# Writing out the loop over the sequences in a two-layer token tower

## The chip, the cores and the metric

One core of one Trainium2 chip. The metric is the device time of one execution in microseconds, from program start to end on that core; it includes about 2 us that lie outside the span of the profiled instructions. Engines are named as in the profile: PE (TensorE matmuls), PEld (its weight loads), DVE (VectorE), ACT (ScalarE), POOL (GpSimd) and SP (SyncE, which issues most DMAs).

## The reference

Input: 8 sequences of 1024 token ids. The model width is 64, and each stage adds to the running value h:

```
h = tanh(concat(emb1[id // 128], emb2[id % 128]) @ W.T + b)      # embedding
h = h + softmax(n(h) n(h)^T / 8) n(h)                            # attention, within a sequence
h = h + gate * (gelu(n(h) W1 + b1) Wd[e] + bd[e])                # best of 8 experts, hidden 256
h = h + ssm(n(h))                                                # 64 -> 128, silu, 5-tap convolution,
                                                                 # silu, decaying scan, 128 -> 64
h = h + sum of the best 2 of 64 experts, hidden 128, relu        # routed experts
```

n() is a layernorm without weights, taken anew ahead of each stage. The output is h, 8 x 1024 x 64, in fp32.

## The kernel before, in words

Everything up to the logits of the last stage runs per sequence: 1024 tokens in T = 8 tiles of 128 tokens on the partitions. Two sequences are in work at a time, in two sets of buffers chosen by the sequence number's parity. `unit(q)` on each engine does the front of sequence q (attention, then the stage with 8 experts) and the back of sequence q-1 (`ssm_in`, convolution, scan, `ssm_out`, router logits), interleaved by hand; with `pre` it also embeds sequence q+1 (`one_hot`, `embedding`, `tanh`, `first_rows`). Each engine has its own program of these units, written in the same order, and they meet by counted semaphores.

The order is: unit(0) without a back; units 1 to 6; `route(0)`, which sorts the tokens of sequences 0 to 3 by their experts (line 1185 on DVE, 839 on PE, 611 on ACT); unit(7) without `pre`; unit(8), the back of sequence 7 alone; `route(1)`. GpSimd scatters each half's rows into expert order once DVE has their places (line 499). Then comes the stage with 64 experts, a pipeline over groups of four blocks with its own hardware loop (`pipeline`, line 322), which gathers by GpSimd (line 511) and adds at the end.

Units 0, 7 and 8 are written out. Units 1 to 6 are a hardware loop of three turns on PE (line 859), ACT (line 626) and DVE (line 928, in `looped`), each turn an odd and an even unit. There a sequence is `Group(i, n)` with the loop's register i: the number is 2i + n, and every value that a semaphore is waited for is worked out in registers by `count` (line 269), `of_parity` (line 273) and `__add__` (line 266). With i None they are constants.

On DVE nearly every instruction is passed through `step` (line 907) or `lagging` (line 915), which make it raise `dve_step` and then wait for that semaphore to reach the number of steps made so far: a constant outside the loop, `base[0] + at[0]` with base[0] = i * 294 inside it. `all_done` (line 912) is the same wait alone.

What DVE does in a unit stands at line 1150. At its head: `layernorm` of h of the other parity (line 990) and `split(2)` (line 1016), whose results PE transposes for ssm_in. `split` raises `xn_ready` at lines 1021 and 1023. Then `context(q, 0)` (line 1030), `convolution` (line 1088, behind ACT's silu of line 571), `context(q, 1)`, `scan` (line 1099), a second layernorm and split, `add_ssm` (line 1106) with a third, `logits`, `expert_gate`, `select` in two parts with `first_rows` of the next sequence between them, `add_experts`; in even units `top_two` (line 1124) comes ahead of the convolution for one sequence and at the unit's end for the next.

What PE does stands at line 808: transposes of q (line 664), then `attention` (line 726), in which `beside(7)` is the transposes of the previous sequence for `ssm_in` and `beside(8)` is `ssm_in` itself (line 781); then `ssm_out`, the hidden layer with the router between its parts, the embedding of the next sequence, the rest of the expert layer and the bias product.

`add_ssm` writes h_all, whose second half (sequences 4 to 7) is until then the landing place of the last stage's weights, which GpSimd splits in three parts each (lines 477 to 489, semaphore `split_step`, 20 steps). In the loop its wait is for 2, 11 and 20 steps in turns 0, 1 and 2.

Of the kernel before, what the change touches and what calls it, by code (L numbers as in the profile page):

```python
# [30 lines left out]
SEQS, SEQ = 8, 1024  # L31
T = SEQ // P
HALVES = 2
TH = SEQS * T // HALVES
# [6 lines left out]
EX = 64  # L41
# [11 lines left out]
PARTS = 3  # L53
EX_BITS = 6
STAGE_E = 16
# [4 lines left out]
def lm_tower(nc, a, out):  # L60
    ctx = ExitStack()
    with ctx:
# [3 lines left out]
        def sem(name):  # L66
            return ctx.enter_context(nc.semaphore(name))
# [177 lines left out]
        w1_loaded, w1_split, b2_loaded, split_step = sem("w1_loaded"), sem("w1_split"), sem("b2_loaded"), sem("split_step")  # L245
# [4 lines left out]
        SJ = 2 * T  # L250
        LAST = SEQS - 1
        HALF = T // 2
        UNIT_LOOPS = SEQS // 2 - 1

        def row(v):
            return v.rearrange("(a n) -> a n", a=1)
# [29 lines left out]
        def parity(g):  # L286
            return g.n % 2
# [230 lines left out]
        def _(act):  # L518
# [8 lines left out]
            def evacuate(q, stage):  # L527
                s = parity(q)
                for k in range(TURNED[stage]):
                    act.wait_ge(tr_ready[stage], q.count(TURNED[stage], k + 1))  # L530
                    if stage == 0:
                        dst, src = (xt, xt_high, xt_low)[k][s][:, :], trp[turn_bank(k)][:, :].bitcast(F16)
                    else:
                        dst, src = xt[s][:, k * 512:(k + 1) * 512], trp[turn_bank(k)][:, :].bitcast(F16)[:, 0:512]
                    act.activation(dst, src, ACT.Copy).then_inc(xt_ready[stage], 1)  # L535
# [6 lines left out]
            def exponentials(q, first, last, earlier=True):  # L542
                for i in range(first, last):
                    act.wait_ge(s_ready, q.count(SJ, i + 1))
                    if i >= 4 or earlier:
                        act.wait_ge(pv_done, q.count(SJ, i - 3))

                    act.activation(ering[:, i % 4, :], wide[i % 4][:, :], ACT.Exp, scale=D ** -0.5).then_inc(exp_done, 1)  # L548
# [19 lines left out]
            def silu1(q):  # L568
                for g in range(2):
                    act.wait_ge(u_ready, q.count(2, g + 1))  # L570
                    act.activation(up[:, parity(q), pad + g * 512:pad + (g + 1) * 512], trp[g][:, :], ACT.Silu,
                                   bias=ssm_col[:, 0:1]).then_inc(silu1_done, 1)

            def silu2(q):
                s = parity(q)
                act.wait_ge(conv_done, q + 1)
                act.activation(ysilu[s], yconv[s], ACT.Silu, bias=ssm_bn[:, 1:2], scale=ssm_bn[:, 0:1]).then_inc(silu2_done, 1)

            def save_rows(q):
                act.activation(xn_all[:, q.tiles(), :], xs[parity(q)][:, :, 1:3, :].rearrange("p t k d -> p t (k d)"),  # L580
                               ACT.Copy).then_inc(xn_saved, 1)

            def unit(q, front=True, back=True, pre=True):
                prev = q.before()
                if front:
                    evacuate(q, 0)
                    exponentials(q, 0, SSM_AT + 3, earlier=back)
                if back:
                    evacuate(prev, 2)
                if front:  # L590
                    exponentials(q, SSM_AT + 3, SSM_AT + 4, earlier=back)
                if back:
                    silu1(prev)
                if front:
                    exponentials(q, SSM_AT + 4, 2 * T, earlier=back)
                if back:
                    silu2(prev)
                if front:
                    evacuate(q, 1)
                    gelu(q)  # L600
                if back:
                    evacuate(prev, 3)
                    save_rows(prev)
                if front:
                    gate_exp(q)
                if pre:
                    tanh(q.after())
                if front:
                    selection(q)
# [13 lines left out]
            tanh(Group(None, 0))  # L623
            unit(Group(None, 0), back=False)
            act.wait_ge(zero_stored, 16 * HALVES * ZEROS)
            with act.Fori(0, UNIT_LOOPS) as i:
                unit(Group(i, 1))
                unit(Group(i, 2))
            route(0)
            unit(Group(None, LAST), pre=False)  # L630
            unit(Group(None, SEQS), front=False, pre=False)
# [15 lines left out]
        def _(pe):  # L647
# [160 lines left out]
            def unit(q, front=True, back=True, pre=True):  # L808
                prev = q.before()
                if front:  # L810
                    transposes(q, 0)
                    xt_there(q, 0)

                    def beside(i):
                        if back and i == SSM_AT:
                            transposes(prev, 2)
                        if back and i == SSM_AT + 1:
                            ssm_in(prev)

                    attention(q, back, beside)  # L820
                elif back:
                    transposes(prev, 2)
                    ssm_in(prev)
                if back:
                    ssm_out(prev)
                if front:
                    hidden_layer(q, back)
                elif back:
                    router(prev)
                if pre:  # L830
                    if back:
                        pe.wait_ge(logits_read, prev + 1)
                    embedding(q.after())
                if front:
                    expert_layer(q, range(4, T))
                    selection_turned(q)
                    expert_biases(q)
# [18 lines left out]

            embedding(Group(None, 0))
            unit(Group(None, 0), back=False)
            with pe.Fori(0, UNIT_LOOPS) as i:
                unit(Group(i, 1))  # L860
                unit(Group(i, 2))
            route(0)
            pe.wait_ge(expert_ready, 1)
            unit(Group(None, LAST), pre=False)
# [37 lines left out]
        def _(dve):  # L902
# [23 lines left out]
            def looped(n, per, body):  # L926
                start = at[0]
                with dve.Fori(0, n) as it:
                    base[0] = it * per
                    body(it)  # L930
                    base[0] = None
                assert at[0] - start == per, at[0] - start
                at[0] = start + n * per
# [51 lines left out]
            def bc(ap, shape):  # L985
                return ap.to_broadcast(shape)
# [119 lines left out]
            def add_ssm(q):  # L1106
                s = parity(q)
                dve.wait_ge(mout_ready, q + 1)
                if q.i is not None:
                    done = EX // STAGE_E * (2 * PARTS - 1)  # L1110
                    dve.wait_ge(split_step, q.i * (done // 2 - 1) + (done - 2 * (done // 2 - 1)))
                step(dve.tensor_tensor(h[s][:, :, :], outp[s][:, :].rearrange("p (t d) -> p t d", d=D), h[s][:, :, :], ALU.add))
                step(dve.tensor_tensor(h_all[:, q.tiles(), :], h[s][:, :, :], bc(ssm_b2[:, :].unsqueeze(1), SH), ALU.add))
                layernorm(h_all[:, q.tiles(), :], s)
                split(3, s)
# [34 lines left out]
            def unit(q, front=True, back=True, pre=True):  # L1150
                prev, s = q.before(), parity(q)
                if back:
                    layernorm(h[1 - s][:, :, :], 1 - s)
                    split(2, 1 - s)
                if front:
                    context(q, 0)
                if back and s == 0:
                    top_two(prev.before())
                if back:
                    convolution(prev)  # L1160
                if front:
                    context(q, 1)
                if back:
                    scan(prev)
                if front:
                    layernorm(h[s][:, :, :], s)
                    split(1, s)
                if back:
                    add_ssm(prev)
                if pre:  # L1170
                    one_hot(q.after())
                if back:
                    logits(prev)
                if front:
                    expert_gate(q)
                    select(q, range(4))
                if pre:
                    first_rows(q.after())
                if front:
                    select(q, range(4, T))  # L1180
                    add_experts(q)
                if back and s == 0:
                    top_two(prev)
# [61 lines left out]
            first_rows(Group(None, 0))  # L1245
            unit(Group(None, 0), back=False)

            def two_units(i):
                unit(Group(i, 1))
                unit(Group(i, 2))  # L1250

            looped(UNIT_LOOPS, DVE_MAIN, two_units)
            route(0)
            for s in range(2):
                step(dve.memset(up[:, s, 0:pad], 0.0))
# [33 lines left out]

DVE_MAIN = 294


# [17 lines left out]
```

## Time and profile before

| what | us |
|---|---|
| median of 3 runs | 1067.49 (1066.09 to 1068.19) |
| the profiled execution, its time | 1068.32 |
| the profiled execution, its span | 1066.4 |
| first turn of the loop ends on DVE (branch at L928) | 291.4 |
| third turn ends | 584.8 |
| mean granted PE clock, share of full | 0.729 |

The span is the time from the first to the last instruction of the profile. A row of a timeline has start and duration in us, engine, line, operation, tiles and shapes; in brackets stands how long the engine was idle before it and what ended that. "issue" there means that nothing in the profile explains the wait. "DVEq" is a semaphore instruction of DVE's sequencer. In a window row the numbers are the window, its length, busy us and count for PE, PEld, DVE, ACT and POOL, the granted PE clock, the DMA share and GB/s.

### The profile page before, as it was taken

To read this page: it belongs to the slowest core of one execution; us is meant where nothing else is said; L and a number is where in the kernel's file an instruction comes from. 1 tells how busy PE (TensorE), PEld (TensorE's weight loads), DVE (VectorE), ACT (ScalarE), POOL (GpSimd) and SP (SyncE) were. 2 spreads that over 40 slices of the span, in tenths; PEclk is the share of its full clock that TensorE was granted. 3 is DMA by queue.
4 is the path that set the end of the run, shared out by engine and by line. 5 is a ranking of instruction groups with operands and counts; after the bars stand their busy time and mean duration, and the time that the engine had idled before them with its cause. 6 is when DMAs were issued, how large, how long until landed. Compare 5 with 4: busy or idle time off the path is not lost. (4 is left out here: it accounts for less than half of the span.)

```text
span 1066.4 us, 16485 instructions
## 1 busy us (share of the span) xinstructions
PE 725.2 (68%) x4499; PEld 546.4 (51%) x4502; DVE 639.2 (60%) x1760; ACT 313.0 (29%) x600; POOL 311.6 (29%) x290
## 2 busy tenths in 40 slices
PE   0556478898969889788984588534399979993000
PEld 0443256476556565565762166221398969893000
DVE  4345988787867887687879777856721111115111
ACT  0222044263343352442630244112133323331000
POOL 0045550000000000000000057740277537733774
PEclk9977767997987889879978587855556565656555
DMA  2953400100001000000010000010133334432111
GB/s 55 377 103 69 68 3 1 21 2 21 1 0 20 0 0 20 1 0 0 0 79 0 1 17 24 26 34 0 26 106 106 108 83 105 109 99 79 36 34 38
DMA packets 80753, 49.93 MB, mean 47 GB/s; under 512 B 54592, under 2 KB 73408, under 8 KB 79552
## 3 DMA queue, kind: packets, MB, share of 16 engines
q1 hardware_dynamic: 72512, 40.99, 14.6%
q0 software_dynamic: 8192, 8.40, 2.9%
q8 instruction: 17, 0.28, 0.1%
q14 instruction: 32, 0.26, 0.1%
HBM read 17.87 MB, written 23.10 MB: 38 GB/s over the span
## 5 line engine op out<-in xcount | busy, mean ns | idle before, releaser
L499 POOL DMA_INDIRECT xs_dram<-xn_all,x_rows x128 | 128.4, 1003 | 568.2 <-DVEq L1228 529.8
L721 PEld LDWEIGHTS outp<-xn,ering 128*128 128x128 f32 x1024 | 141.7, 205 | 23.2 <-issue 5.0
L1274 DVE TENSOR_TENSOR ering<-outp,idx_all 128x64 f32<-128x64 f32 x256 | 40.3, 218 | 163.4 <-PE outp L894 163.0
L721 PE MATMUL outp<-xn,ering 128*128 128x65 f32 x1024 | 136.1, 282 | 1.1 <-ACT ering L548 0.6
L894 PE MATMUL outp<-moe_w,ht 128*128 x512 | 114.8, 401 | 16.3 <-DVEq L1264 8.3
L765 PE MATMUL wide<-ffn_wd,ht 128*128 128x512 f32 x256 | 122.2, 629 | 0.0
L894 PEld LDWEIGHTS outp<-moe_w,ht 128*128 128x128 f32 x512 | 106.5, 308 | 24.0 <-issue 23.9
L639 ACT ACTIVATE ht<-wide,moe_b 128x128 f32<-128x128 f32 x256 | 73.0, 368 | 150.0 <-PE wide L688 146.3
L688 PE MATMUL wide<-ering,moe_w 128*128 128x128 f16 x768 | 96.2, 300 | 10.9 <-DVEq L1221 5.1
L535 ACT ACTIVATE xt<-trp 128x512 f16<-128x512 f16 (+1 forms) x56 | 34.2, 656 | 230.0 <-PE trp L677 230.0
L677 PE MATMUL trp<-ident,xs 128*128 128x128 f16 x384 | 37.9, 264 | 93.3 <-DVEq L1021 58.4
L548 ACT ACTIVATE ering<-wide 128x512 f32<-128x512 f32 x128 | 75.1, 597 | 72.1 <-PE wide L711 72.0
L688 PEld LDWEIGHTS wide<-ering,moe_w 128*128 x768 | 87.6, 146 | 16.7 <-issue 12.6
L677 PEld LDWEIGHTS trp<-ident,xs 128*128 128x128 f16 x384 | 30.8, 119 | 101.7 <-issue 101.6
L511 POOL DMA_INDIRECT idx_all<-ys_dram,y_rows x64 | 64.1, 1002 | 46.6 <-DMA ys_dram<-ering 27.4
L765 PEld LDWEIGHTS wide<-ffn_wd,ht 128*128 128x128 f32 x256 | 49.4, 200 | 54.4 <-issue 54.1
L511 POOL DMA_INDIRECT xn_all<-ys_dram,y_rows x64 | 60.4, 944 | 39.9 <-DMA ys_dram<-ering 20.7
L792 PE MATMUL outp<-ssm_w2bc,gst 128*128 128x64 f32 x128 | 41.1, 425 | 36.9 <-DVEq L1104 36.9
L1071 DVE TENSOR_REDUCE xca<-gst 128x64 f32<-128x512 f32 x64 | 62.7, 1021 | 0.0
L709 PE MATMUL wide<-hots,xt 128*128 128x512 f16 x128 | 56.2, 439 | 9.5 <-ACT hots L535 9.5
L711 PE MATMUL wide<-hots,xt 128*128 128x512 f16 x128 | 56.3, 440 | 0.0
L792 PEld LDWEIGHTS outp<-ssm_w2bc,gst 128*128 128x128 f32 x128 | 34.6, 331 | 38.8 <-DVEq L1104 38.8
(195 smaller groups left out, 1075.1 us busy)
## 6 DMA issues: line engine op xcount, KB each, us to landing
xs_dram<-xn_all SPq DMA_DIRECT2D x8, 1024.0 KB, 15.3
ys_dram<-ering SPq DMA_DIRECT2D x64, 128.0 KB
idx_all<-idx_dram SPq DMA_DIRECT2D x8, 512.0 KB, 5.2
h_all<-in_L_ffn_W SPq DMA_DIRECT2D x8, 512.0 KB, 7.1
idx_all<-in_L_ffn_b SPq DMA_DIRECT2D x1, 2048.0 KB, 7.0
xs_dram<-xn_all,x_rows POOLq DMA_INDIRECT x128, 2.1
out<-h_all SPq DMA_DIRECT2D x8, 256.0 KB, 2.6
ering<-xs_dram SPq DMA_TRANSPOSE x64
```

The source lines that it names most:

```text
L499: pool.indirect_dma_start(out=xs_dram[half][:, :], out_offset=bass.IndirectOffsetOnAxis(ap=x_rows[half][:, k, t:t + 1], axis=0), in_=xn_al ...
L511: pool.indirect_dma_start(out=yg[half][:, k, t, :], out_offset=None, in_=ys_dram[half][:, :], in_offset=bass.IndirectOffsetOnAxis(ap=y_row ...
L548: act.activation(ering[:, i % 4, :], wide[i % 4][:, :], ACT.Exp, scale=D ** -0.5).then_inc(exp_done, 1)
L639: last = act.activation(hbt[u][:, j * P:(j + 1) * P], wide[u][:, j * P:(j + 1) * P], ACT.Relu, bias=moe_b1[:, bass.ds(e, 1)])
L677: last = pe.transpose(trp[turn_bank(k)][:, :].bitcast(F16)[:, j * P:(j + 1) * P], rows_, ident16[:, :])
L688: last = pe.matmul(out_, moving if weights_move else w, w if weights_move else moving, start=(part == 0), stop=(part == PARTS - 1))
L711: pe.matmul(wide[i % 4][:, :], xt[s][:, m * P:(m + 1) * P], xt_low[s][:, g * 512:(g + 1) * 512], start=False, stop=True).then_inc(s_ready, 1)
L721: last = pe.matmul(outp[s][:, n * W65:(n + 1) * W65], ering[:, i % 4, n * P:(n + 1) * P], xn[s][:, m, :], start=(m == 0 and n == 0), stop= ...
L765: last = pe.matmul(wide[t % 4][:, :], ht[:, parity(q), c, t * P:(t + 1) * P], ffn_wd[:, c, :, :].rearrange("p e d -> p (e d)"), start=(c = ...
L792: pe.matmul(outp[s][:, t * D:(t + 1) * D], gst[:, s, t * P:(t + 1) * P], ssm_w2bc[:, :], start=True, stop=False)
L894: last = pe.matmul(outp[o][:, j * D:(j + 1) * D], hbt[u][:, j * P:(j + 1) * P], moe_w2[:, bass.ds(e, 1), :].rearrange("p a n -> p (a n)"), ...
L1071: return dve.tensor_reduce(acc[:, t, :], dtmp[s][:, t % 2, :, :].rearrange("p e d -> p d e"), AX, ALU.add)
```

## The change

Units 1 to 6 are written out on PE, ACT and DVE, as units 0, 7 and 8 are: every `Group` has i None, so numbers, slices and waited values are constants. The helper `looped` has no more callers. The wait in `add_ssm` for the split of the weights is made once, for all 20 steps, at sequence 4, the first whose rows lie in the second half of h_all. SP's and GpSimd's programs are not edited, nor is the pipeline of the last stage.

```diff
@@ scalar engine @@
-            with act.Fori(0, UNIT_LOOPS) as i:
-                unit(Group(i, 1))
-                unit(Group(i, 2))
+            for n in range(1, LAST):
+                unit(Group(None, n))
@@ tensor engine @@
-            with pe.Fori(0, UNIT_LOOPS) as i:
-                unit(Group(i, 1))
-                unit(Group(i, 2))
+            for n in range(1, LAST):
+                unit(Group(None, n))
@@ vector engine, add_ssm @@
-                if q.i is not None:
-                    done = EX // STAGE_E * (2 * PARTS - 1)
-                    dve.wait_ge(split_step, q.i * (done // 2 - 1) + (done - 2 * (done // 2 - 1)))
+                if q.n * T == TH:
+                    dve.wait_ge(split_step, EX // STAGE_E * (2 * PARTS - 1))
@@ vector engine, main @@
-            def two_units(i):
-                unit(Group(i, 1))
-                unit(Group(i, 2))
-
-            looped(UNIT_LOOPS, DVE_MAIN, two_units)
+            for n in range(1, LAST):
+                unit(Group(None, n))
```

## Rows read from the trace of the kernel before

**Rows 1.** Page, part 1: busy time, share of the span, instructions.

```profile
PE 725.2 (68%) x4499; PEld 546.4 (51%) x4502; DVE 639.2 (60%) x1760; ACT 313.0 (29%) x600; POOL 311.6 (29%) x290
```

**Rows 2.** Chain of waits in 600 to 690 us, its first piece: start, us, what.

```profile
676.94 0.09 issue
```

**Rows 3.** Instructions of lines 928 and 859: count, ns min/median/max, first and last start.

```profile
L928 DVEq COMPARE_BRANCH  x3: 55/63/72, 291.4 to 584.8; - x3
...
L859 PEldq COMPARE_BRANCH  x3: 83/220/234, 278.2 to 571.7; - x3
```

**Rows 4.** Windows: a turn of the loop, ssm_in in unit 5 and in unit 7.

```profile
291.41:438.14 146.73, 125.09 (x796) 88.74 (x796) 116.66 (x338) 58.37 (x83) 0.00 (x0) 0.85 0.04 8
...
447.65:453.47 5.82, 5.82 (x24) 3.77 (x25) 1.17 (x4) 3.65 (x5) 0.00 (x0) 0.50 0.00 0
630.55:635.33 4.78, 4.78 (x24) 3.12 (x25) 1.17 (x4) 3.41 (x5) 3.67 (x4) 0.64 0.09 31
```

**Rows 5.** Timeline of DVE, end of unit 4 and unit 5 (loop).

```profile
437.55 0.18 DVE L1135 COPY top_val<-v 128x16 f32 x1
437.85 0.17 DVE L1136 CAST top_idx<-i 128x16 uint32 x1
441.09 0.69 DVE L993 TENSOR_REDUCE stat<-h 128x8 f32<-128x512 f32 x1 [3.07 <-issue]
...
443.94 0.17 DVE L999 TENSOR_SCALAR stat<-stat 128x8 f32<-128x8 f32 x1
444.14 0.17 DVE L1002 TENSOR_SCALAR stat<-stat 128x8 int32<-128x8 int32 x1
...
454.44 0.88 DVE L1094 TENSOR_SCALAR ht<-up,ssm_taps 128x512 f32<-128x512 f32 x2 [5.20 <-ACT up L571]
```

**Rows 6.** Timeline of PE in unit 5 (loop).

```profile
441.37 1.00 PE L721 MATMUL outp<-xn,ering 128*128 128x65 f32 x8
447.65 1.01 PE L677 MATMUL trp<-ident,xs 128*128 128x128 f16 x8 [5.28 <-DVEq L1021]
```

**Rows 7.** Timeline of DVE in unit 4 (loop), its two contexts.

```profile
373.59 0.18 DVE L1035 RECIPROCAL stat<-outp 128x4 f32<-128x4 f32 x1 [1.89 <-PE outp L721]
...
385.39 0.18 DVE L1035 RECIPROCAL stat<-outp 128x4 f32<-128x4 f32 x1 [0.61 <-PE outp L721]
```

**Rows 8.** Timeline of DVE, start of unit 7 (written out).

```profile
623.60 0.06 DVE L1256 MEMSET up<- 128x2 f32 x1
623.80 0.69 DVE L993 TENSOR_REDUCE stat<-h 128x8 f32<-128x512 f32 x1
...
626.99 0.17 DVE L1002 TENSOR_SCALAR stat<-stat 128x8 int32<-128x8 int32 x1
627.20 0.17 DVE L1004 TENSOR_TENSOR stat<-stat 128x8 f32<-128x8 f32 x1
```

**Rows 9.** Timeline of PE in unit 7 (written out).

```profile
630.55 0.72 PE L677 MATMUL trp<-ident,xs 128*128 128x128 f16 x8 [3.98 <-DVEq L1021]
```

**Rows 10.** DMA queues in 437.9 to 441.1, 291.4 to 584.8 and 608 to 765 us.

```profile
q14 instruction: 1, 0.01, 0.8%
...
q14 instruction: 14, 0.11, 0.1%
...
q8 instruction: 4, 0.07, 0.2%
```

**Rows 11.** Instructions of line 910, the wait in step.

```profile
L910 DVEq ALU_OP  x435: 40/40/47, 150.7 to 584.6; - x145
```

**Rows 12.** Timeline of DVE in unit 8 (written out).

```profile
728.86 0.17 DVE L1135 COPY top_val<-v 128x16 f32<-128x16 f32 x1
729.07 0.17 DVE L1136 CAST top_idx<-i 128x16 f32<-128x16 uint32 x1
```

**Rows 13.** Instructions of moe_w on GpSimd, the copies of the split.

```profile
L482 POOL CAST moe_w<-h_all x12: 1889/1930/2232, 67.9 to 147.4; 128x2048 bf16<-128x2048 f32 x12
```

**Rows 14.** Waits of PE in 608 to 682 us: in total, times, longest.

```profile
PE trp L677 <- issue: 0.3, 1, 0.3
```

More of the change, by code:

```diff
@@ L252, in lm_tower @@
         HALF = T // 2
-        UNIT_LOOPS = SEQS // 2 - 1
         def row(v):
@@ L1288, in _ @@
                 dve.sem_inc(out_ready, 1)
-DVE_MAIN = 294
 def kernel(**inputs):
```

## The prediction

> **What bounds the kernel now.** I began with the page: TensorE (PE) is busy for 68% of the span of 1066.4 us and VectorE (DVE) for 60% [rows 1], so no engine is full, and a share says nothing about the loop. The chain of waits does not reach the loop: its first piece starts at 676.94 us [rows 2], behind all that the change touches. The loop's branches stand between 291.4 and 584.8 us [rows 3], so I read it by its timeline. "Unit n" is the call unit(n): the attention of sequence n beside the state-space layer of sequence n-1. Two of them, an odd and an even one, are a turn of the loop, 146.73 us long; DVE works for 116.66 us of it and PE for 125.09 [rows 4].
>
> DVE's branch stands behind top_two and ahead of a layernorm that belongs to an odd unit. The last instruction before it ends at 438.02 us and the next starts at 441.09, an idle time of 3.07 us that ends on nothing but "issue" [rows 5]. PE finishes an attention step at 442.37 and then stands for 5.28 us until 447.65, released by the split (L1021) that ends this very layernorm [rows 6]. Then DVE waits 5.20 us for ScalarE's silu (L571), which follows PE's ssm_in [rows 5]. So in odd units the chain is DVE's top_two, branch, layernorm and split, then PE, then ScalarE, then DVE's convolution. In even units PE is late: DVE waits 1.89 and 0.61 us for the attention (L721) ahead of its two contexts [rows 7].
>
> **Part 1, the branch.** It is compared three times [rows 3] and taken twice, since the third ends the loop. The two taken ones stand in units 3 and 5. Unit 7 is written out already, and there the layernorm starts 0.14 us behind the instruction before it (623.80 against 623.60 + 0.06) [rows 8]. So DVE gets back 3.07 - 0.15 = 2.92 us at each. Does it arrive? PE's stand of 5.28 us is longer than 2.92, so after the change DVE still comes last, and all of it reaches ssm_in. Late next is PE's own attention step, but only after another 2.4 us. Two of these make 5.84 us. PE's own branch takes 0.22 us [rows 3]; I cost it at nothing, since PE's next transposes wait for a split of DVE. Were that cover gone, it would be worth about 0.3 us a turn.
>
> The branch instruction of DVE itself takes 0.06 us [rows 3]. In the gap one packet of instructions arrives [rows 10]: DVE has jumped to code that it no longer held. The Trainium skill, "Advanced Engine Details and Errata", Control Flow Timing, puts a compare-and-branch at about 108 ns; by it alone two branches give 0.2 us, and the time would be near 1063.8. The row has 3.07 us, and the row decides. The Trainium skill, "Runtime: NRT & Kernel Launch", Instruction fetch mechanics, says that a taken branch whose target is outside the two pages held must wait for a fetch; the trace agrees, with 3.07 us and the packet.
>
> **Part 2, registers and counted waits.** In the loop a counted wait of DVE needs an ALU_OP of 40 ns, 435 of them for the helper step alone [rows 11]. Most hide behind the running instruction: within a layernorm, one short step starts 0.03 us behind the end of the last in the loop (444.14 against 443.94 + 0.17) and 0.04 us in the written-out unit 7 (627.20 against 626.99 + 0.17) [rows 5, 8]. They show where one wait follows another. In top_two the CAST starts 0.12 us behind the COPY in the loop (437.85 against 437.55 + 0.18) and 0.04 us in unit 8 (729.07 against 728.86 + 0.17) [rows 5, 12]: 0.08 us. Such spots, on the chain: two in each top_two ahead of a layernorm of an odd unit, or of route (3 times: 0.5 us); and at the starts of select's two parts, of the reduce behind them and of the scan some three a unit over six units, of which all_done, which becomes a wait of its own, takes a third back (1.0 us). Together 1.5 us, an estimate. Bounds: 0, all swallowed by stretches in which PE is late, and 3, six units of six such spots of 0.08 us.
>
> The rewritten wait on split_step costs nothing either way: GpSimd's last copy of the split starts at 147.4 us and takes 2 [rows 13], long before the unit in which the new wait stands (unit 5, for sequence 4). No DMA, matmul or queue entry is moved, SP and GpSimd run the same programs, and all behind route(0), the scatter included, is released by DVE and shifts as a block.
>
> **Part 3, the clock.** Behind the stand of 5.28 us the 24 matmuls up to ssm_in's end had a granted clock of 0.50, the lower level of 1.2 GHz, and took 5.82 us [rows 4]. In unit 7 the stand was 3.98 us [rows 9], and the same 24 had 0.64 and took 4.78 us [rows 4]. After the change the stand in units 3 and 5 is about 5.28 - 2.92 - 0.3 = 2.1 us, shorter than both. So I take unit 7's gain, 5.82 - 4.78 = 1.0 us each, 2.0 in all, on the chain. Bounds: if all 24 run at the upper level they need at best half, so up to 2.9 us each, of which ScalarE's work between them leaves perhaps 1.6, with a later low stretch less +5 in all; against it, later low stretches move in time and may fall where PE is late, which I let cost as much as was gained, -2.
>
> **The sum.** 5.84 + 1.5 + 2.0 = 9.3 us. The profiled execution took 1068.32 us, 1.9 more than its span and 0.8 above the median of 1067.49. So 1068.3 - 9.3 = 1059.0 in its terms, 1058.2 in those of the median. The ends: 5.84 + 0 - 2 = 3.8 and 5.84 + 3 + 5 = 13.8, that is 1063.7 and 1053.7.
>
> **The rivals.** (a) *The clock takes.* The stall goes, but low stretches land elsewhere: 5.84 + 1.5 - 1.5 = 5.8, 1061.7. For it: nothing in a row says where they land. (b) *Upper level throughout.* 5.84 + 1.5 + 4.5 = 11.8, 1055.7. (c) *The stall was covered.* If PE's step hung on something else, only the small terms would come back: 1066.0. Against it: the stand names L1021, and 5.28 is more than 2.92. (d) *Slower: straight-line code starves PE.* In the last two turns no instruction packet came over q8, only 14 over q14; in 608 to 765 us, the written-out units 7 and 8, q8 fetched 4 [rows 10]. So units 3 to 6 will need about 8 that were not there. The place is PE at each edge of such a page. It decides from 9.3 / 8 = 1.2 us each; at 2 us, less than DVE lost at its branch, 8 x 2 - 9.3 = 6.7 gives 1074.2. Against it: in unit 7, which fetched, PE's only stand put down to issue was 0.3 us [rows 14]. The Trainium skill's same section says that sequential refills are mostly hidden, which speaks for the forecast. (e) *The edit does nothing*, registers stay: units 0, 7 and 8 come from the same functions with constants and show the shorter gap of rows 12, so I give it no chance.
>
> **Chances.** Forecast (1056.7 to 1060.2) 0.62, (a) 0.14, (b) 0.12, (c) 0.07, (d) 0.05. A difference of 0.2%, 2.1 us, is about what a measurement of this kernel can tell from no change. (c) lies at 1.5 us, near that border: 0.04 of it goes to "same", 0.03 to "faster". Faster 0.62 + 0.14 + 0.12 + 0.03 = 0.91, same 0.04, slower 0.05. The range 1054.0 to 1062.8 holds the forecast, (b) and nearly all of (a), and leaves out (c) and (d).
>
> **What the profile would show.** Right: no DVE idle over 0.3 us between the CAST of L1136 and the reduce of L993; PE's stand ahead of the transposes (L677) near 2.1 us in units 3 and 5; the 24 matmuls behind it in under 5 us; an odd and an even unit in about 142.4 us, from 146.7; no ALU_OP from L910; q8 packets in the units' stretch. Wrong: PE idle on "issue" at places that repeat with the length of the code (d); an attention step that ends behind DVE's layernorm (c); a lower granted clock in ssm_in or in the hidden layer (a).

## The result

The changed kernel takes 1053.21 us (median of 4, 1052.49 to 1055.13), the kernel before 1067.14 in the same comparison: a ratio of 0.9873, 95% interval 0.9849 to 0.9896, a gain of 13.9 us. A second measurement of the same kernel gave 1053.26 and 0.9879 (0.9865 to 0.9893). The forecast was 1058.2 us, 9.3 below its own base, and the lower end of its range 1054.0: the direction was right, the size was not. Executions of one kernel differ by 2 us and more (in one run below by 11), and a trace shows a single one.

The page after, busy times, clock and the queues of instructions:

```profile
span 1051.9 us, 15202 instructions
...
PE 719.8 (68%) x4501; PEld 542.9 (52%) x4502; DVE 637.2 (61%) x1760; ACT 312.0 (30%) x600; POOL 309.4 (29%) x290
...
q8 instruction: 29, 0.48, 0.2%
q14 instruction: 23, 0.19, 0.1%
```

PE works 5.4 us less than before and DVE 2.0 (719.8 and 637.2 us; before 725.2 and 639.2, [rows 1]), with the same work. So most of the 14.5 us of span are waits that went, and a part is matmuls that ran faster. The instruction queue q8 carried 29 packets instead of 17, q14 23 instead of 32.

DVE at the end of unit 4 and in unit 5, to be read against [rows 5]. Line numbers are those of the changed kernel, one to four lower here:

```profile
401.25 0.22 DVE L1044 TENSOR_TENSOR gate<-outp,ffn_bg 128x64 f32<-128x64 f32 x1 [1.08 <-PE outp L747]
...
429.62 0.17 DVE L1131 COPY top_val<-v 128x16 f32<-128x16 f32 x1
429.83 0.17 DVE L1132 CAST top_idx<-i 128x16 f32<-128x16 uint32 x1
430.15 0.69 DVE L990 TENSOR_REDUCE stat<-h 128x8 f32<-128x512 f32 x1
...
441.48 0.88 DVE L1091 TENSOR_SCALAR ht<-up,ssm_taps 128x512 f32<-128x512 f32 x2 [3.20 <-ACT up L570]
...
450.05 2.29 DVE L1100 TENSOR_TENSOR_SCAN gst<-ssm_bn,ht 128x1024 f32<-128x1024 f32 x1
...
470.85 0.69 DVE L1116 TENSOR_TENSOR up<-outp,moe_br 128x512 f32<-128x512 f32 x1 [2.03 <-PE outp L686]
```

The layernorm (L990) starts 0.15 us behind the CAST, where it was 3.07. The CAST follows the COPY after 0.04 us, where it was 0.12. The convolution's wait, in its bracket, fell from 5.20 to 3.20 us. Three rows of before with the same operations, not shown ahead:

```profile
409.09 0.23 DVE L1047 TENSOR_TENSOR gate<-outp,ffn_bg 128x64 f32<-128x64 f32 x1 [1.07 <-PE outp L749]
...
463.27 2.29 DVE L1103 TENSOR_TENSOR_SCAN gst<-ssm_bn,ht 128x1024 f32<-128x1024 f32 x1
...
484.88 0.69 DVE L1120 TENSOR_TENSOR up<-outp,moe_br 128x512 f32<-128x512 f32 x1 [2.58 <-PE outp L688]
```

Subtracting row from row says where unit 5 gained. The gate of unit 4 (409.09 to 401.25) is 7.84 us ahead; the layernorm (441.09 to 430.15) 10.94; the convolution (454.44 to 441.48) 12.96; the scan (463.27 to 450.05) 13.22; the router's logits (484.88 to 470.85) 14.03. So the stretch to the layernorm gave 3.10 us, the one to the convolution 2.02, to the scan 0.26, to the logits 0.81: 6.19 us in all. Unit 3 gives 6.14 by the same rows. Units 2, 4 and 6 together give 1.2. From one layernorm of an odd unit to the next (290.02 to 430.15) it is now 140.1 us, where the forecast had 142.4. About 1.2 us of the difference of the two profiles lies in front of all this: the gate of unit 0, whose code did not change, starts at 98.05 instead of 99.22 us.

PE in unit 5, to be read against [rows 6]:

```profile
433.46 1.00 PE L719 MATMUL outp<-xn,ering 128*128 128x65 f32 x8
436.80 0.72 PE L675 MATMUL trp<-ident,xs 128*128 128x128 f16 x8 [2.33 <-DVEq L1018]
...
438.83 1.46 PE L686 MATMUL trp<-xt,ssm_w1t 128*128 128x512 f16 x6
440.12 0.38 PE L707 MATMUL wide<-hots,xt 128*128 128x512 f16 x1
```

And the windows of ssm_in (24 matmuls, against 447.65:453.47 in [rows 4]) and of scan's end to the logits, after and, last, before:

```profile
436.80:440.12 3.32, 3.32 (x24) 2.09 (x25) 1.16 (x4) 2.88 (x5) 0.00 (x0) 1.00 0.02 5
452.34:470.85 18.51, 16.89 (x106) 12.96 (x107) 14.71 (x49) 6.74 (x10) 0.00 (x0) 0.72 0.00 1
...
465.56:484.88 19.32, 17.71 (x106) 13.19 (x107) 14.72 (x49) 6.78 (x10) 0.00 (x0) 0.69 0.00 0
```

The stand is 2.33 us. Behind it the granted clock is 1.00, and the 24 matmuls take 3.32 us, where they took 5.82 at 0.50. This is the larger part of what the forecast missed.

### The profile page after: what moved, and what is told of

Read it like the earlier page. It is cut to its first block and busy times, and to the rows that moved or that the text cites. A ratio compares the mean times of both kernels' runs of the same rounds, so it can differ in the third digit from the quotient of the medians.

```text
span 1051.9 us, 15202 instructions
## 1 busy us (share of the span) xinstructions
PE 719.8 (68%) x4501; PEld 542.9 (52%) x4502; DVE 637.2 (61%) x1760; ACT 312.0 (30%) x600; POOL 309.4 (29%) x290
```

## The experiments

Theory A: DVE's fetch behind its taken branch, and the lower clock of PE behind the stand that it causes, are nearly all of the gain. Rivals: PE's and ACT's branches and registers (B), DVE's registers and counted waits by their own time (B too), and no part for the clock (C). A "filled" kernel below has matmuls of constants, whose result nobody reads, in a stand of PE.

### Which engine

First run: DVE's units written out, with its new wait in `add_ssm`, PE and ACT left in their loops. Second: the reverse.

```diff
 # first, on the kernel before
-            looped(UNIT_LOOPS, DVE_MAIN, two_units)
+            for n in range(1, LAST):
+                unit(Group(None, n))
 # second, on the kernel before, for act and pe
-            with pe.Fori(0, UNIT_LOOPS) as i:
-                unit(Group(i, 1))
-                unit(Group(i, 2))
+            for n in range(1, LAST):
+                unit(Group(None, n))
```

> Only DVE's units 1 to 6 are written out; PE and ACT keep their loops and registers. Theory A (DVE's fetch behind its taken branch, and the lower clock of PE that follows the stand it causes, are nearly all of the gain): 13 of the 13.9 us come back, 1054 us. Theory B (a good part of the gain beyond the forecast comes from PE's and ACT's registers and branches): 1057 us or more.

Measured: 1053.5 us, ratio 0.9866 (0.9846 to 0.9885), the whole gain.

> Only PE's and ACT's units 1 to 6 are written out; DVE keeps loop, branch, registers and counted waits. Theory A: within 1 us of the kernel before, 1067 us. Theory B: 2 to 5 us faster, 1062 to 1065 us.

Measured: 1067.32 us, ratio 1.0015 (0.9992 to 1.0038), ten runs from 1062.55 to 1073.7: no gain, and by the interval at most 0.9 us of one. The stand of PE in unit 5, in the one and in the other:

```profile
437.80 0.72 PE L677 MATMUL trp<-ident,xs 128*128 128x128 f16 x8 [2.25 <-DVEq L1021]
...
446.33 1.01 PE L676 MATMUL trp<-ident,xs 128*128 128x128 f16 x8 [5.34 <-DVEq L1019]
```

It is 2.25 us where DVE is written out and 5.34 where it is not. So the gain is DVE's, and what PE and ACT do in registers costs nothing that can be measured.

### Branch without registers, or registers without branch

```diff
 # third run: three loops of one turn each, on all engines
-            with pe.Fori(0, UNIT_LOOPS) as i:
-                unit(Group(i, 1))
-                unit(Group(i, 2))
+            for k in range(UNIT_LOOPS):
+                with pe.Fori(0, 1) as i:
+                    unit(Group(i, 2 * k + 1))
+                    unit(Group(i, 2 * k + 2))
```

> All three engines run three loops of one turn each: every value is still worked out in registers, every counted wait is there, but no branch is ever taken. Theory A: the fetch stall and the clock behind it go (3 + 2 + 1 us at each of two places, about 12), the registers' 1.5 us stay: 1055 to 1056 us. Theory B (registers and counted waits are the larger part of the unexplained 4.6 us): 1059 us or more.

Measured: 1054.91 us, ratio 0.9885 (0.9868 to 0.9901). It says nothing of registers: the trace has 83 ALU_OPs on DVE, where the changed kernel has 80 and the one before 1037, so the compiler made the register of a loop of one turn a constant. What it does show is that three branches that are not taken cost at most 1.7 us, within the spread (1054.11 to 1059.33).

So the loop on DVE was cut elsewhere:

```diff
 # DVE, on the changed kernel; head = layernorm, split(2), context(q, 0); tail = the rest
-            for n in range(1, LAST):
-                unit(Group(None, n))
+            unit(Group(None, 1), tail=False)
+
+            def turn(i):
+                unit(Group(i, 1), head=False)
+                unit(Group(i, 2))
+                unit(Group(i, 3), tail=False)
+
+            looped(2, DVE_MAIN, turn)
+            unit(Group(None, 5), head=False)
+            unit(Group(None, 6))
...
```

> The changed kernel, but DVE runs a loop of two turns over the later part of unit 1 to the head of unit 5, cut just ahead of the convolution: registers and counted waits in four of six units, and one taken branch at a place where DVE waits 3.2 us for ssm_in anyway (the loop of one turn tried before had its registers folded into constants, so it said nothing of them). Theory A (registers are 1.5 us, a fetch stall that lies in a wait costs nothing): 1 to 1.5 us slower than the changed kernel, 1054 to 1055 us. Theory B (registers carry the unexplained 4.6 us): 3 us slower or more, 1056 us and up.

Measured: 1059.26 us, ratio 0.9934 (0.9908 to 0.996): 6 us slower than the changed kernel, as theory B had it, and outside what A expected. Its trace shows how, though. DVE at the end of unit 4 of that kernel, PE in its unit 5, and the window of the 24 matmuls:

```profile
432.96 0.17 DVE L1132 CAST top_idx<-i 128x16 uint32 x1
433.29 0.69 DVE L990 TENSOR_REDUCE stat<-h 128x8 f32<-128x512 f32 x1
...
440.02 0.72 PE L675 MATMUL trp<-ident,xs 128*128 128x128 f16 x8 [2.70 <-DVEq L1018]
...
442.46 2.77 PE L686 MATMUL trp<-xt,ssm_w1t 128*128 128x512 f16 x6
...
440.02:445.02 5.00, 4.96 (x24) 2.72 (x25) 1.16 (x4) 3.55 (x5) 0.00 (x0) 0.67 0.02 5
```

No branch stands ahead of this layernorm (0.16 us behind the CAST). The registers lengthened PE's stand by 0.37 us, from 2.33 to 2.70. The first matmuls behind it (0.72 us for the 8 transposes) are as quick as in the changed kernel, but then the clock falls, and ssm_in's six take 2.77 us instead of 1.46: the 24 take 5.00 us instead of 3.32. The taken branch itself costs nothing here: unit 3, which holds it, takes as long from the layernorm to the convolution (12.73 us) as unit 5, which has none (12.70). Theory A', formed here: the registers cost little by themselves and much by tipping the clock.

### Putting the wait back, in three sizes

```diff
 # DVE, on the changed kernel, n_ = 4 and 2 products of 128x512, then one of 128x256
                 if back:
+                    if q.n in (3, 5):
+                        for _ in range(n_):
+                            step(dve.tensor_tensor(xc[:, :, :], h[1 - s][:, :, :], h[1 - s][:, :, :], ALU.mult))
                     layernorm(h[1 - s][:, :, :], 1 - s)
```

> The changed kernel, with four products of 128x512 of no use (0.72 us each, 2.9 us) ahead of the first layernorm of units 3 and 5 on DVE, where the fetch stall was. Theory A: the stand of PE is back at 5.2 us and the lower clock behind it too, so the loss is twice what is put in, 2 x 5.5 us: 1064 us. Theory C (the clock is no part of it; the gain at this place is the stall alone): 2 x 2.9 us, 1059 us.

Measured: 1066.31 us, ratio 0.9995 (0.9982 to 1.0008). No branch, no register, and the whole gain is gone: 5.8 us put in cost 13.1, 2 us more than theory A had, and far from C's 1059.

> The changed kernel with 1.45 us of useless products ahead of the first layernorm of units 3 and 5. PE's stand grows from 2.3 to 3.8 us, about that of unit 7. Theory A: loss 2 x (1.45 + 1.1), 1058 us, since a stand of 3.8 us loses part of the clock; a loss in proportion to the 13 us of the run with 2.9 us would be 6.5, 1059.7 us; with the clock unchanged 2.9, 1056 us.

Measured: 1058.51 us, ratio 0.9938 (0.9917 to 0.996), 5.3 above the changed kernel for 2.9 put in. Theory A had 1058, a loss in proportion 1059.7: the interval holds both, and only the unchanged clock (1056) lies outside.

> The changed kernel with one useless product of 128x256 (0.45 us) ahead of the first layernorm of units 3 and 5, so that PE's stand is about 2.8 us, as in the rotated loop. Theory A' (a stand of 2.3 us keeps the upper level and one of 2.7 loses it; that is what DVE's registers cost in the rotated loop): loss 2 x (0.45 + 1.9), 1058 us. Theory E (a longer stand costs in proportion, the rotated loop's 6 us have another cause): loss about 1 us, 1054 us.

Measured: 1058.53 us, ratio 0.9933 (0.9913 to 0.9953), beside 1053.26 for the changed kernel in the same comparison: 0.9 us put in cost 5.3. A cost in proportion would have been 1 us. Even the shortest of its six executions (1055.62, the traced one) is 2.0 above the longest of the changed kernel beside it. For the two larger sizes the stand in unit 5, for the smallest those in units 3 and 5, each with its window:

```profile
442.68 1.01 PE L675 MATMUL trp<-ident,xs 128*128 128x128 f16 x8 [5.22 <-DVEq L1018]
...
438.52 0.72 PE L675 MATMUL trp<-ident,xs 128*128 128x128 f16 x8 [3.77 <-DVEq L1018]
...
295.20 0.72 PE L675 MATMUL trp<-ident,xs 128*128 128x128 f16 x8 [2.78 <-DVEq L1018]
...
436.84 1.01 PE L675 MATMUL trp<-ident,xs 128*128 128x128 f16 x8 [4.30 <-DVEq L1018]
```

```profile
442.68:448.50 5.82, 5.82 (x24) 3.77 (x25) 1.16 (x4) 3.65 (x5) 0.00 (x0) 0.50 0.01 3
...
438.52:443.31 4.79, 4.79 (x24) 3.07 (x25) 1.17 (x4) 3.39 (x5) 0.00 (x0) 0.64 0.02 3
...
295.20:300.08 4.88, 4.88 (x24) 2.67 (x25) 1.16 (x4) 3.55 (x5) 0.00 (x0) 0.67 0.00 0
...
436.84:441.48 4.64, 4.64 (x24) 3.53 (x25) 1.17 (x4) 3.41 (x5) 0.00 (x0) 0.63 0.02 4
```

Behind stands of 5.22, 3.77 and 2.78 us the clock of the same 24 matmuls was 0.50, 0.64 and 0.67, and they took 5.82, 4.79 and 4.88 us. So 1.6 us are lost in them behind the shortest already, and 2.5 behind one nearly twice as long. Unit 5 of the smallest size is not as it was meant: PE stood 4.30 us there and not 2.8, since its attention steps had ended earlier against DVE's layernorm, and the clock was 0.63.

> The changed kernel once more, beside the three that follow: 1053.2 us, between 1052 and 1056.

Measured: 1053.26 us.

### Filling the stand

If the clock is a cause of its own, it must come back while the branch and its stall stay:

```diff
 # PE, on the kernel before
+            def fill(k):
+                moving = table_parts[:, :, :, :].rearrange("p a k d -> p (a k d)")
+                for _ in range(k):
+                    pe.matmul(trp[0][:, 0:6 * D], ones[:, :], moving, start=True, stop=True)
...
                         if back and i == SSM_AT:
+                            if parity(q):
+                                fill(22)
                             transposes(prev, 2)
...
 # the next two runs, in place of fill(22)
+                            fill({1: 30, 3: 12, 5: 12, 7: 20}.get(q.n, 0))
```

> The kernel before, with 22 matmuls of constants (384 columns, bf16, result never read) on PE ahead of the transposes for ssm_in in odd units, that is in the stand of 5.28 us; branch and registers stay. Theory A (the low clock behind the stand costs 2 us in ssm_in and 0.8 later, in units 3 and 5, and something in unit 1): 5 to 8 us faster, 1059 to 1062 us. Theory C (clock no part): same or slower, 1066 to 1069 us.

Measured: 1060.21 us, ratio 0.9948 (0.9928 to 0.9967): 6.1 us faster than the kernel before, with more work on PE and DVE's program untouched. In unit 3:

```profile
297.91 0.72 PE L677 MATMUL trp<-ident,xs 128*128 128x128 f16 x8 [1.75 <-DVEq L1028]
...
299.97 1.46 PE L688 MATMUL trp<-xt,ssm_w1t 128*128 128x512 f16 x6
...
297.91:301.26 3.35, 3.35 (x24) 2.09 (x25) 1.16 (x4) 2.90 (x5) 0.00 (x0) 1.00 0.00 0
```

The last stand is 1.75 us, the clock 1.00, and the 24 matmuls take 3.35 us. This is the clearest run for the clock, for DVE still pays for its branch, as the bracket of its layernorm shows. Behind it stand the convolution and the router's logits of unit 5:

```profile
291.35 0.69 DVE L1000 TENSOR_REDUCE stat<-h 128x8 f32<-128x512 f32 x1 [3.14 <-issue]
...
445.82 0.49 DVE L1101 TENSOR_SCALAR ht<-up,ssm_taps 128x512 f32<-128x512 f32 x1 [3.03 <-ACT up L571]
...
475.53 0.69 DVE L1127 TENSOR_TENSOR up<-outp,moe_br 128x512 f32<-128x512 f32 x1 [1.93 <-PE outp L688]
```

These two rows also part the clock from the registers, which this kernel still has. From convolution to logits unit 5 took 30.44 us before (454.44 to 484.88), 29.71 here and 29.37 in the changed kernel (441.48 to 470.85): 0.7 us is the clock's, 0.3 the registers'. Unit 3 says the same (30.40, 29.63 and 29.38). The trace is of the shortest of five executions (1056.18, 10.1 us below the kernel before), with all four odd units at 1.00 behind the filling; the median gained 6.1, so the others did not gain as much.

> The rotated loop of DVE (registers in four units, branch hidden), with matmuls of constants in PE's stand ahead of ssm_in (30 in unit 1, 12 in units 3 and 5, 20 in unit 7). Theory A': the clock stays up, and what is left of the registers' 6 us is their own time on the chain, about 1.5: 1051 to 1055 us. Theory B (registers cost time wherever PE's clock stands): 1057 to 1060 us.

Measured: 1055.0 us, ratio 0.9887 (0.9859 to 0.9915), but from 1049.91 to 1059.54 in six runs. The median lies at the upper end of what A' had, 4.3 us below the rotated loop without filling; three of the six executions lie where B had them, so this run does not decide between the two. The spread is too wide to put a number on the registers' own time. The traced execution is one of the longer (1057.65). Its ssm_in ran at 1.00 in units 3 and 5, but in unit 5 a low stretch fell on the attention ahead of it: four steps took 1.80 us each, where the changed kernel has 1.61 once and then 1.00. So PE was late, DVE's context waited 1.50 us for it, and the 2.11 us of filling came on top:

```profile
431.77 1.80 PE L719 MATMUL outp<-xn,ering 128*128 128x65 f32 x8
...
438.87 2.11 PE L809 MATMUL trp<-table_parts,ones 128*128 128x384 bf16 x12
...
439.07 0.18 DVE L1038 RECIPROCAL stat<-outp 128x4 f32<-128x4 f32 x1 [1.50 <-PE outp L719]
```

> The changed kernel with the same matmuls of constants ahead of ssm_in. Units 3 and 5 are at the upper level already; units 1 and 7 should gain 2 and 1.5 us. Theory A': 1049 to 1051 us. Theory C (filling brings nothing): 1053 us.

Measured: 1052.01 us, ratio 0.9867 (0.9852 to 0.9881), 1.3 us better than the changed kernel beside it, with intervals that overlap. Less than expected; whether it is a gain at all stays open. The trace shows why little came: the 24 matmuls of units 1 and 7 rose to 1.00, but in unit 3, which had 1.00 without filling, they now had 0.64 and took 4.78 us, behind 12 filling matmuls and a last stand of only 1.88 us:

```profile
293.55 0.72 PE L675 MATMUL trp<-ident,xs 128*128 128x128 f16 x8 [1.88 <-DVEq L1024]
...
293.55:298.33 4.78, 4.78 (x25) 3.19 (x25) 1.17 (x4) 3.41 (x5) 0.00 (x0) 0.64 0.02 3
```

The other long stand of each unit, ahead of ssm_out:

```diff
+                if front and back:
+                    pe.wait_ge(silu1_done, q.count(2, 0))
+                    fill(18)
                 if back:
                     ssm_out(prev)
```

> The changed kernel, with 18 such matmuls in the other stand of PE, 3.7 us ahead of ssm_out in units 1 to 7, behind which the granted clock is low for 10 us. Theory A: ssm_out and the hidden layer run at the upper level, some 2 us a unit, 7 units: 1037 to 1043 us. Theory D (the low stretch behind ssm_out does not come from the stand, or DVE's layernorm holds that part anyway): 1051 to 1055 us.

Measured: 1058.18 us, ratio 0.9933 (0.9912 to 0.9953): 5 us slower than the changed kernel, worse than either theory. Units 1 to 6 of the changed kernel and of this one, then, of this one, scan to logits of unit 2 and PE's stand in unit 3:

```profile
200.00:560.00 360.00, 313.42 (x2002) 219.65 (x2000) 301.00 (x875) 145.11 (x206) 0.00 (x0) 0.88 0.04 11
...
238.15:258.71 20.56, 15.35 (x117) 10.46 (x115) 17.00 (x50) 6.73 (x10) 0.00 (x0) 0.92 0.02 7
200.00:560.00 360.00, 311.49 (x2089) 211.62 (x2088) 298.07 (x869) 145.84 (x206) 0.00 (x0) 0.92 0.04 11
...
296.02 1.01 PE L675 MATMUL trp<-ident,xs 128*128 128x128 f16 x8 [2.33 <-DVEq L1026]
...
299.28 2.69 PE L686 MATMUL trp<-xt,ssm_w1t 128*128 128x512 f16 x6
```

The filling did lift the granted clock, from 0.88 to 0.92 over the units, and from 0.75 to 0.92 between scan and logits of unit 2, but that stretch took 20.56 us against 20.74 (238.61 to 259.35) unfilled: a gain of 0.2. DVE is busy for 17.0 us of that stretch with and without filling, which leaves PE little to give. And in unit 3 the stand of 2.33 us, as long as in the changed kernel, was now followed by the lower level: the 24 matmuls took 5.79 us at 0.50 (ssm_in 2.69 us instead of 1.46). In unit 5 they took 4.78 at 0.64 behind 3.83 us. These two places alone lose 2.5 and 1.5 us, most of the 5. So the length of the last stand does not settle the level alone. What else does, these runs leave open.

## Why the prediction was wrong

**The chain** was read rightly. It named DVE's branch, the layernorm, PE's stand, ssm_in, silu and the convolution for odd units, and the rows after have each of them earlier in that order.

**Part 1** held: 2.92 us forecast at each taken branch, 3.07 - 0.15 = 2.92 found in the idle time of L993/L990; the stand was forecast at 2.1 us and is 2.33. Late next was, as said, still DVE. The writing out of PE and ACT, costed at nothing, is nothing (second run).

**Part 2** was 1.5 us by its own time. Up to the layernorm of unit 5 the stretch gave 3.10, 0.2 beyond the branch (0.3 forecast); units 2, 4 and 6 gave 1.2 together. The size fits in the main, but that part missed what these tenths do: with them left in, the stand is 2.7 us and the clock falls (rotated loop). "Small" was judged by their own length. And they show in the odd units too: 0.2 us each up to the layernorm and 0.3 each behind the convolution, so 2.2 us in all.

**Part 3, the clock, is the step that failed.** The term was mis-sized: 1.0 us a unit, "unit 7's gain", and 2.0 in all. In the 24 matmuls it measured 5.82 - 3.32 = 2.5 us. On the chain 2.0 of it arrived, since ScalarE's silus, with their table load, come last then. Behind the convolution the stretch to the logits gave 1.07 more, of which the kernel with the filled stand puts 0.7 down to the clock and 0.3 to the registers. So the clock gave 2 x (2.0 + 0.7) = 5.5 us instead of 2.0: 3.5 us too little. The registers gave 2.2 instead of 1.5, 0.7 too little, and the branch was right. Together that is 4.2 of the 4.6 us by which the time was missed; the rest lies ahead of the units and in the spread. The mistake was in the reasoning from unit 7: its stand of 3.98 us was taken as nearly as good as 2.1, though its clock of 0.64 showed that something was lost already. The text said that the stand would be "shorter than both" and still took the value of the nearest row. Its own bound for the clock, 5 us, was 0.5 too narrow, and the range, cut at 1054.0, ended 0.8 us above the measured time.

**The rivals.** (b), the upper level throughout, is what happened in units 3 and 5; it was put at 1055.7 and had 0.12. (c) and (d) fell. (a) fell as a price for the whole: only unit 7, whose 24 matmuls took 5.08 us instead of 4.78 (clock 0.58 instead of 0.64), lost a little, though the filled rotated loop shows that such a move can happen. For (d): q8 fetched 13 packets between 278 and 550 us, more than the 8 forecast, and no stand of PE there ends on issue for over 0.7 us, as before. DVE lost its time at the two taken branches, and one packet of instructions came in each gap; that the fetch is the whole of the 3.07 us is read from this and was not tried by itself. The Trainium skill, "Runtime: NRT & Kernel Launch", Instruction fetch mechanics, says that a taken branch out of the two pages held has to wait for its target page. The traces agree, with the packet in the gap, and with a layernorm 0.16 us behind the CAST once the branch was moved elsewhere (rotated loop).

```profile
q8 instruction: 13, 0.21, 0.3%
q14 instruction: 8, 0.07, 0.1%
...
PE trp L675 <- issue: 2.9, 4, 0.7
```

## What to carry to other kernels

Here a hardware loop cost VectorE about 3 us at each taken branch, and TensorE and ScalarE nothing that could be measured: look for an idle time on "issue" at the loop's seam, engine by engine, and write the loop out, or move the seam into a wait. Count with a stall twice: its own length, and what the clock of TensorE loses behind the stand that it makes; 0.45 us put in at two places cost 5.3 by the median. When a term rests on "shorter than both rows", its value may lie beyond the rows and not at the nearer one, and the range has to reach there. Filling a stand with matmuls is no safe remedy: it gave 6.1 us back in one kernel and cost 5 in another.

## What the runs showed of the hardware that was not expected

The same 24 matmuls took 3.3 us at a granted clock of 1.00, 4.6 to 5.1 at 0.57 to 0.67 and 5.8 at 0.50. Which it was did not follow from the stand of PE ahead of them alone. Odd units of the traced executions:

| kernel, unit | stand, us | clock | 24 matmuls, us |
|---|---|---|---|
| changed, 5 | 2.33 | 1.00 | 3.32 |
| changed, stand filled, 3 | 1.88 | 0.64 | 4.78 |
| three loops of one turn, 1 | 2.17 | 0.50 | 5.82 |
| changed, stand before ssm_out filled, 3 | 2.33 | 0.50 | 5.79 |
| rotated loop, 5 | 2.70 | 0.67 | 5.00 |
| 0.45 us put in, 3 | 2.78 | 0.67 | 4.88 |
| 1.45 us put in, 5 | 3.77 | 0.64 | 4.79 |
| before, 5 | 5.28 | 0.50 | 5.82 |
| 2.9 us put in, 3 | 6.73 | 0.57 | 5.14 |

In the odd units traced, every stand of 2.70 us or more was followed by a clock of 0.67 or less, but not the lower the longer it was, and shorter stands by either. What else decides it, no run here takes apart.
